# Values' product moved to the bank of u's transposes, which go ahead of up; queries' split alone in its bank; second norm's activation later

## What was changed

The upper half of `wabs` is split into two quarters: `fbank` (u's transposes) and `obank`, which from stage 6 on (`pv_early` false) takes the values' product, and in which h's transposes go too. TensorE does u's and h's transposes before up and no longer after it, and waits there for the copies of the last values' product; the values' product in turn waits for ScalarE's copies of u's and h's transposes of the same step, and is at the same place in steps with and without the queries' split. `abank` is left to the split, to the maxima and to the attention's transposes. The second subtraction of the split moves behind the fourth pair of score matmuls, and its last copy to the end of ScalarE's step. ScalarE takes the first exponential ahead of the weights' absolute values, h's copy directly after u's, and the second norm's activation after the fourth exponential.

```diff
--- before.py
+++ after.py
@@ -155,9 +155,9 @@
         up_ps = ps("up_ps", [P, IB])
         abank = ps("abank", [P, 512])
         wabs = ps("wabs", [P, CH])
-        down_ps, fbank = wabs[:, 0:E], wabs[:, 512:1024]
+        down_ps, obank = wabs[:, 0:E], wabs[:, 512:768]
         abank_bf = abank[:, :].bitcast(BF16)
-        fbank_bf = fbank.bitcast(BF16)
+        fbank_bf, hbank_bf = wabs[:, 768:1024].bitcast(BF16), obank.bitcast(BF16)
         wbank = [gate_ps[:, :].bitcast(BF16), up_ps[:, :].bitcast(BF16)]
 
 
@@ -245,6 +245,7 @@
         out_done = sem("out_done")
         out_stored = sem("out_stored")
         abank_read = sem("abank_read")
+        o_copied = sem("o_copied")
         fbank_read = sem("fbank_read")
         w_loaded = [sem(f"w_loaded{i}") for i in range(3)]
 
@@ -298,11 +299,16 @@
                     return [("o", 4 * b + 2 * half + c) for c in range(NC)]
             return [None, None]
 
-        def in_q(uses):
-            return uses[0] is not None and uses[0][0] == "q"
+        def in_q(s):
+            uses, g = extra_uses(s), stage(s, LAG_PV)
+            return uses[0] is not None and uses[0][0] == "q" and g is not None and pv_early(g)
+        def pv_early(g):
+            return g + LAG_PV <= W_STEPS[-1] + 2
 
         s_bank, s_before, in_bank = {}, {}, {}
         for s in range(FIRST, LAST):
@@ -318,10 +324,12 @@
         a_order, f_order = [], []
         for s in range(FIRST, LAST):
             extra = extra_uses(s)
-            a_order += [extra[0], ("pv", stage(s, LAG_PV)), extra[1]]
+            g = stage(s, LAG_PV)
+            a_order += [extra[0], ("pv", g) if g is not None and pv_early(g) else None, extra[1]]
             f_order += [("u", stage(s, LAG_DOWN)), ("h", tile(s, LAG_HT))]
-        a_order = [use for use in a_order if use and use[1] is not None]
+        a_order = [use for use in a_order if use]
         f_order = [use for use in f_order if use[1] is not None]
+        EARLY = sum(use[0] == "pv" for use in a_order)
         a_read = {use: n + 1 for n, use in enumerate(a_order)}
         f_read = {use: n + 1 for n, use in enumerate(f_order)}
 
@@ -516,7 +524,10 @@
                     act.wait_ge(pv_done, g + 1)
                     if g >= KV:
                         act.wait_ge(o_transposed, 4 * (g // KV - 1) + 2 * (g % KV // 4) + 2)
-                    sc.activation(oT[:, g % KV, :], abank[:, 0:S], ACT.Copy).then_inc(abank_read, 1)
+                    if pv_early(g):
+                        sc.activation(oT[:, g % KV, :], abank[:, 0:S], ACT.Copy).then_inc(abank_read, 1)
+                    else:
+                        sc.activation(oT[:, g % KV, :], obank, ACT.Copy).then_inc(o_copied, 1)
 
             def extra(use):
 
@@ -537,6 +548,7 @@
                               ACT.Copy, scale=0.0, bias=1.0).then_inc(k_ones, 1)
             for s in range(FIRST, LAST):
                 uses = extra_uses(s)
+                exps(s, 0)
                 n = chunk(s, 1)
                 if n is not None:
                     act.wait_ge(w_norm, n + 1)
@@ -546,7 +558,6 @@
                     if n + 3 < NCHUNK:
                         act.wait_ge(w_max, n + 1)
                         load_weights(n + 3)
-                exps(s, 0)
                 v = stage(s, LAG_DOWN + 1)
                 if v is not None and v % NB == NB - 1 and v < STEPS - 1:
                     act.wait_ge(down_done, v + 1)
@@ -563,13 +574,20 @@
                 v = stage(s, LAG_DOWN)
                 if v is not None:
                     act.wait_ge(u_transposed, v + 1)
+                    if tile(s, LAG_HT) is not None:
+                        act.wait_ge(h_transposed, tile(s, LAG_HT) + 1)
                     if v >= 2:
                         act.wait_ge(down_done, v - 1)
                     sc.activation(uT[:, v % 2].rearrange("p c i -> p (c i)"), fbank_bf[:, 0:IB], ACT.Copy).then_inc(fbank_read, 1)
+                t = tile(s, LAG_HT)
+                if t is not None:
+                    act.wait_ge(h_transposed, t + 1)
+                    if t >= 2:
+                        act.wait_ge(up_ready, NB * (t - 1))
+                    sc.activation(hT[:, t % 2].rearrange("p c i -> p (c i)"), hbank_bf[:, 0:E], ACT.Copy).then_inc(fbank_read, 1)
                 q_term(uses[0], 1)
                 exps(s, 2)
-                q_term(uses[0], 2)
-                if not in_q(uses):
+                if not in_q(s):
                     attended(s)
                 n = chunk(s, 3)
                 if n is not None:
@@ -581,19 +599,14 @@
                     else:
                         sc.activation(wd[:, k % 2 * 8:k % 2 * 8 + 8, k // 2 * P:k // 2 * P + P],
                                       wbank[n % 2].rearrange("p (c i) -> p c i", c=8), ACT.Copy).then_inc(w_placed, 1)
+                exps(s, 3)
                 t = tile(s, LAG_LN2)
                 if t is not None:
                     act.wait_ge(l2_shift, t + 1)
                     act.wait_ge(y8_done, t)
                     sc.activation(y, xr[:, t // NC, t % NC], ACT.Identity, bias=shift2[:, :], scale=rstd2[:, :]).then_inc(l2_done, 1)
-                t = tile(s, LAG_HT)
-                if t is not None:
-                    act.wait_ge(h_transposed, t + 1)
-                    if t >= 2:
-                        act.wait_ge(up_ready, NB * (t - 1))
-                    sc.activation(hT[:, t % 2].rearrange("p c i -> p (c i)"), fbank_bf[:, 0:E], ACT.Copy).then_inc(fbank_read, 1)
-                exps(s, 3)
-                if in_q(uses):
+                q_term(uses[0], 2)
+                if in_q(s):
                     attended(s)
                 extra(uses[1])
                 b = early(s, LAG_LN)
@@ -858,7 +871,10 @@
                     last.then_inc(m_transposed, 1)
                 if kind == "o":
                     b, half, c = i // 4, i // 2 % 2, i % 2
-                    pe.wait_ge(abank_read, max(a_read[use] - 1, a_read["pv", KV * b + 4 * half + 3]))
+                    pe.wait_ge(abank_read, a_read[use] - 1)
+                    g = KV * b + 4 * half + 3
+                    if not pv_early(g):
+                        pe.wait_ge(o_copied, g + 1 - EARLY)
                     for j in range(4):
                         last = te.transpose(abank[:, j * P:j * P + P], oT[:, 4 * half + j, c * P:c * P + P], identf[:, :])
                     last.then_inc(o_transposed, 1)
@@ -878,12 +894,28 @@
                 if g is not None:
                     pe.wait_ge(exp_done, 4 * g + 4)
                     pe.wait_ge(va_set, NC * (g // KV + 1))
-                    pe.wait_ge(abank_read, a_read["pv", g] - 1)
+                    if pv_early(g):
+                        pe.wait_ge(abank_read, a_read["pv", g] - 1)
+                    else:
+                        pe.wait_ge(fbank_read, f_before(s + 1))
+                    if g == EARLY:
+                        pe.wait_ge(w_rounded, NCHUNK)
+                    if g > EARLY:
+                        pe.wait_ge(o_copied, g - EARLY)
+                    home = abank[:, 0:S] if pv_early(g) else obank
                     for tc in range(NC):
                         for j in range(G):
-                            last = te.matmul(abank[32 * j:32 * j + 32, 0:S], va[:, g // KV % 4, tc, g % KV, :],
+                            last = te.matmul(home[32 * j:32 * j + 32, :], va[:, g // KV % 4, tc, g % KV, :],
                                              pt[g % 2][:, tc, j * S:j * S + S], start=(tc == 0), stop=(tc == NC - 1))
                     last.then_inc(pv_done, 1)
+            def f_before(s):
+                return sum(stage(r, LAG_DOWN) is not None for r in range(FIRST, s)) + sum(tile(r, LAG_HT) is not None for r in range(FIRST, s))
+            def late_values(s):
+                return max(0, min(s - LAG_PV, STEPS) - EARLY)
 
             for s in range(FIRST, LAST):
                 uses = extra_uses(s)
@@ -901,34 +933,36 @@
                 extra(uses[0])
                 exp_scores(s, 1)
                 max_scores(s, 1)
+                vd = stage(s, LAG_DOWN)
+                if vd is not None:
+                    pe.wait_ge(uq_done, vd + 1)
+                    pe.wait_ge(fbank_read, f_before(s))
+                    pe.wait_ge(o_copied, late_values(s))
+                    for j in range(IB // P):
+                        last = te.transpose(fbank_bf[:, j * P:(j + 1) * P], uq[:, j * P:(j + 1) * P], ident[:, :])
+                    last.then_inc(u_transposed, 1)
+                tn = tile(s, LAG_HT)
+                if tn is not None:
+                    pe.wait_ge(yq_done, tn + 1)
+                    pe.wait_ge(fbank_read, f_before(s))
+                    pe.wait_ge(o_copied, late_values(s))
+                    for j in range(EC):
+                        last = te.transpose(hbank_bf[:, j * P:j * P + P], yq[:, j * P:j * P + P], ident[:, :])
+                    last.then_inc(h_transposed, 1)
                 if vf is not None:
```

(18 more changed lines are left out.)

## The program it belongs to

```python
def attention(q, k, v):             # q: 8 x 256 x 512, k = v = ctx: 8 x 256 x 128
    scores = einsum("bkgsd,bktd->bkgst", qh, kh) / sqrt(16)
    return einsum("bkgst,bktd->bkgsd", softmax(scores), vh)

x = x + attention(layernorm(x), ctx, ctx)
y = layernorm(x)
gate = q_act(y) @ q_w(w_gate).T     # 512 -> 2048
up = q_act(y) @ q_w(w_up).T
x = x + q_act(silu(gate) * up) @ q_w(w_down).T
```

## Where the time went without the edit

| | us |
|---|---|
| measured time, median of 3 runs | 603.73 (601.92 to 604.62) |
| the profiled execution's own time | 602.32 |
| its span in the profile | 600.2 |
| TensorE (PE) matmuls busy | 467.5 (78%) |
| VectorE (DVE) busy | 514.8 (86%) |
| ScalarE (ACT) busy | 366.1 (61%) |
| GpSimd (POOL) busy | 342.3 (57%) |
| granted TensorE clock, mean | 0.984 |

### One profiled run, no edit

The page is one execution under the profiler, slowest core; times in us unless marked ns, Lnnn a source line. Parts: engine busy times, 40 slices in busy tenths (PEclk is TensorE's granted clock), DMA queues, the critical chain, the costliest instruction groups (busy, mean ns, idle before and its releaser), DMA issues.

```text
span 600.2 us, 10496 instructions
## 1 busy us (share of the span) xinstructions
PE 467.5 (78%) x3344; PEld 236.8 (39%) x3344; DVE 514.8 (86%) x1001; ACT 366.1 (61%) x659; POOL 342.3 (57%) x380
## 2 busy tenths in 40 slices
PE   0426465477868789998998999899799989986675
PEld 0223233233433445454444545445454544442232
DVE  5997999998866599889979988999899887788784
ACT  7645443468758457765875776666566677743331
POOL 5785666555522076546555653745555476677664
PEclk9999999998899899999999999999999999999997
DMA  6496997523961933655191518138240000000000
GB/s 226 134 181 180 208 175 182 131 76 55 123 89 27 130 41 53 61 112 71 39 124 52 72 34 131 38 39 70 30 72 2 20 22 1 20 19 0 18 19 35
DMA packets 61877, 46.68 MB, mean 78 GB/s; under 512 B 3712, under 2 KB 52608, under 8 KB 61824
## 3 DMA queue, kind: packets, MB, share of 16 engines
q1 hardware_dynamic: 53264, 32.12, 34.6%
q10 hardware_dynamic: 8560, 13.90, 8.4%
HBM read 33.55 MB, written 12.06 MB: 76 GB/s over the span
## 4 chain that ended last, share of the span: by engine, by line
PE 37%; DVE 20%; issue 13%; POOL 11%; ACT 8%; DMA 7%; SPq 2%; ACTq 2%; POOLq 0%; DVEq 0%
PE abank L884 7%; DVE nm L643 6%; PE scores L816 5%; PE gate_ps L898 5%; PE wabs L940 5%; PE scores L834 5%; DMA kT<-q_scratch 5%; PE up_ps L907 4%; DVE wmax L619 3%; DVE ffn L697 3%; POOL ffn L408 2%; ACT pt L495 2%; POOL ffn L449 2%; ACTq L529 2%; DVE ffn L689 2%
## 5 line engine op out<-in xcount | busy, mean ns | idle before, releaser
L643 DVE TENSOR_REDUCE nm<-scores 128x2 f32<-128x512 f32 x256 | 173.0, 683 | 36.7 <-PE scores L816 35.6
L495 ACT ACTIVATE pt<-scores 128x512 f32<-128x512 f32 x256 | 150.5, 595 | 38.5 <-PE scores L834 35.8
L408 POOL TENSOR_TENSOR ffn<-ffn,u_inv 128x512 fp8e4<-128x512 f32 x64 | 67.1, 1049 | 119.9 <-DVE u_inv L629 119.3
L816 PE MATMUL scores<-kT,qT 96*128 96x256 bf16 x512 | 108.4, 301 | 32.4 <-ACT pt L495 24.2
L834 PE MATMUL scores<-qT,kT 99*128 99x512 bf16 x256 | 100.5, 393 | 2.4 <-DVE nm L643 2.1
L816 PEld LDWEIGHTS scores<-kT,qT 96*128 96x128 bf16 x512 | 49.9, 106 | 80.9 <-ACT pt L495 38.5
L449 POOL TENSOR_TENSOR ffn<-ffn,u_exp 128x512 bf16<-128x512 fp8e4 x64 | 67.0, 1048 | 23.8 <-DVE ffn L754 23.8
L417 POOL TENSOR_TENSOR ffn<-ffn,wscale 128x1024 bf16<-128x1024 bf16 x24 | 45.7, 1902 | 53.5 <-DVE ffn L703 53.5
L940 PE MATMUL wabs<-wT,ffn 128*128 128x512 bf16 x256 | 67.6, 387 | 10.3 <-ACT ffn L568 10.2
L884 PE MATMUL abank<-pt,va 128*32 128x256 f32 x1024 | 71.1, 397 | 1.4 <-ACT qTs L506 1.0
L907 PE MATMUL up_ps<-wT,ffn 128*128 128x512 bf16 x256 | 66.1, 380 | 4.9 <-DVE ffn L763 4.9
(11 more groups left out here) (82 smaller groups left out, 755.3 us busy)
## 6 DMA issues: line engine op xcount, KB each, us to landing
qT<-q_scratch SPq DMA_DIRECT2D x96, 128.0 KB, 5.7
q_scratch<-qTs SPq DMA_DIRECT2D x8, 960.0 KB, 9.5
xr<-in_x SPq DMA_DIRECT2D x8, 512.0 KB, 8.3
out<-xr SPq DMA_DIRECT2D x16, 256.0 KB, 2.3
xr<-in_L_ffn_w_gate ACTq DMA_DIRECT2D x6, 512.0 KB, 4.3
kT<-q_scratch SPq DMA_DIRECT2D x48, 64.0 KB, 6.7
xr<-in_L_ffn_w_up ACTq DMA_DIRECT2D x5, 512.0 KB, 7.8
xr<-in_L_ffn_w_down ACTq DMA_DIRECT2D x5, 512.0 KB, 5.5
```

Source lines behind the costliest of these rows:

```text
L408: gp.tensor_tensor(blocks(u8), blocks(u[v % 2]), spread(u_inv[:, :]), ALU.mult, saturate=False).then_inc(u8_done, 1)
L495: sc.activation(pt[g % 2][:, tc, hp * 512:hp * 512 + 512], s_bank["exp", 4 * g + n][:, :], ACT.Exp, scale=float(D) ** -0.5).then_inc(exp_d ...
L643: ve.tensor_reduce(nm[:, b % 2, c, h:h + 2], scores, AX.X, ALU.max, negate=True).then_inc(max_done, 1)
L816: last = te.matmul(s_bank["max", 4 * g + n][:, j * S:j * S + S], qT[b % 2][0:KROWS, G * kv + 2 * hp + j, c * P:c * P + P], kT[b % 3][0:KRO ...
```

## Forecast, written ahead of the run

TensorE was taken to set the pace from stage 6 on, VectorE close behind. Terms of 7 + 3 - 4 - 1 = 5 us less gave 598.7 us, between 591.5 and 606.

## Timing with the edit

Change in run time: +1.9%.

The changed kernel took 614.3 us (median of 4 runs, 609.59 to 617.38) against 603.74 us of the kernel before (601.92 to 604.62): the ratio is 1.0189, with a 95% interval of 1.0147 to 1.0232, so it is slower, by about 2%. The changed kernel's profiled execution, the quickest of its four, took 609.59 us with a span of 607.3 us; 600.2 us before. So the two traces show 7.1 us of loss, the medians 10.6 us.

The account below looks back on a forecast made before the run.

Parts of the forecast that it names:

- The bound: From stage 6 on, TensorE sets the pace (46.50 of 50 us busy), VectorE 45.41; at most about 4 us in 50 winnable.
- The split's wait: Second subtraction of the queries' split, before the values' product: its wait for ScalarE's copy goes, about 7 us won.
- The second norm's activation: Placed behind the fourth exponential it holds up score matmuls less: 3 us won of their 12.3 us waiting for exponentials.
- The new wait for the copies: Values' product: h's copy ends some 0.4 us late in 16 steps, about 6 us, 4 counted in the full pipeline.
- The clock: From stage 6 on, TensorE and VectorE were taken to run at the full granted clock.
- The slower case: Third exponential delayed, h's copy waits in every tile: about 1 us in each of 16 tiles, 609 us; chance of slower 0.16.

## Review

### Why the prediction was wrong

The change made the kernel 10.6 us slower (614.30 against 603.74 us); forecast were 5 us less. The main cause is that the values' product, a block of 16 matmuls in each step, was put behind new waits in two phases, the drain and the weights' phase. In the drain (steps 64 to 75, with exponentials and FFN but no maxima) it waits for ScalarE's copies of u's and h's transposes: 5.8 us in 8 waits, none before. In the weights' phase, where it still shares a bank with the queries' split, it waits for the split's last copy, which the change made later: 2.9 us in 3 waits, 0.3 us in one before. With these two put back (the product to its old bank in the drain, the split to its old places in the steps of the weights' phase) and all else as changed, the kernel took 604.0 us, beside 612.8 us of the changed one and 602.4 us of the kernel before on the same chip.

How the 8.8 us are shared between the two is open. The product put back in the drain alone gave 605.6, 612.7 and 613.0 us, which hardly tells it from the changed kernel. Steps 12 to 15, those of the split, took 30.2 us in the changed kernel's quickest execution, and 32.3 and 33.4 us in two other kernels with the later copy; in four kernels with the copy at its old place they took 27.8 to 28.8 us. So this part may cost more than the 2.1 us that the changed kernel's own trace shows.

Point by point:

- *The bound.* That TensorE sets the pace in the full pipeline (steps 26 to 63), with VectorE close behind, held. The step that failed is the next one: the sum was made from waits of the full pipeline alone (200 to 450 us), as though the change acted only there. It also acts on steps in which the product stays in the old bank, and on the drain, and neither was summed; even of the 6 us reckoned for late copies of h only the 4 us of the full pipeline entered. In these two places the change lost 2.1 us (steps 12 to 15) and 6.6 us (the drain).
- *The split's wait, 7 us to be won.* Where the product had moved, TensorE's waits for the split (5.2 us in 9 before, from 200 to 450 us) are gone, as forecast; that the time came down by as much is not shown. Missed were the three steps of the weights' phase: steps 12 to 15, which took 28.1 us, took 30.2 us, and 27.8 us once the split was back at its old place there.
- *The second norm's activation, 3 us.* The score matmuls' wait for exponentials fell from 12.3 to 6.2 us in the same stretch, twice the forecast. The part of the norm in it was not run alone.
- *The new wait for the copies, 4 us in the full pipeline, in the steps with h's transposes.* There it was 1.5 us, five times 0.3 us, all of it for u's copy and in the steps in which ScalarE issues the maxima's loads; the other steps show none. In the drain it was 5.8 us. That there are no maxima matmuls there to cover it fits, but was not tested apart. The twelve steps behind the last maximum took 71.7 us, not 65.2, and 67.6 us with both pieces put back, where the product no longer waits. So the wait was foreseen, but priced in the wrong phase and for the wrong copy.
- *The clock.* The sum took full clock for granted. In the changed kernel it fell to half (1.2 of 2.4 GHz) three times in the full pipeline, each time after TensorE had stood idle for about 1.3 us and then 0.3 us around the step in which ScalarE issues the maxima's loads (three DMA issues, 1.8 us of its queue, once per batch); there 3 us in a row have a granted clock of 0.50. With those loads on SyncE's queue no such stretch was left in that phase; the changed kernel won 9 to 11 us by it, the kernel before 5.4 us. So some 4 to 6 us more hung on that idle stretch in the changed kernel, of which the clock is a part. The kernel before has nearly the same idle time (1.58 us in one piece) without a fall. What goes with a fall in the traces is the second, short wait, the product's for u's copy: the changed kernel and the one with both pieces put back have it at five such steps each from 215 to 460 us, and the clock fell at six of these ten. Three kernels with those loads on ScalarE but the product in its old bank (the one before, the one with u's transposes moved alone, the changed one with the product back in all stages) show no fall at any of their fifteen. That the split of the idle time itself decides was not tested.
- *The slower case* was priced at 609 us, for late copies of h in every tile. That copies would hold up TensorE was right; that it would be h's in every tile was not: h's copy accounts for 1.5 us of the product's waits in the drain and for none in the full pipeline.

The full pipeline did gain: its 38 steps took 250.0 us and not 253.3, even with the falls of the clock, and with the loads on SyncE 244.1 us against 250.3. Which part of the change gained it is not shown, since u's transposes moved ahead of up alone, with bank, split and norm as before, took 249.9 us there. The gain was paid back ahead of it and behind it.

That order, a plausible culprit since up then waits for GpSimd, did not cost in sum for u's transposes: alone in the kernel before, it gave 600.3 us against 602.4 us (ratio 0.9972, 0.9951 to 0.9993). Two losses stay open. Steps 16 to 25 lost 2.5 us (64.0 against 61.5 us); they took 64.5 us with both pieces put back and 64.0 us with u's transposes moved alone, with a granted clock of 0.92, 0.90 and 0.89 against 0.97 before. And the drain with both pieces put back stayed 2.4 us longer than before: it has waits for GpSimd of 3.0 us at u's transposes and 2.9 us at h's, and h's ahead of up were not run alone.

Why must the product wait for a copy of other columns at all? The kernel's semaphores keep the whole bank: u's transposes, h's and the product share it, and in the trace the product starts 0.25 us after the end of u's copy (486.76 to 487.01 us). The Trainium skill's page "PSUM — Partial Sum Buffer", section "PSUM bank collisions raise a hardware error", says that TensorE's write and another engine's access to one bank and quadrant at a time is an error, at other columns of it too; no run here tried to overlap them. Of the clock, the Trainium skill's page "TensorE: Matmul & The Clock Gate", section "What's actually happening", says that half rate is the default and activity releases it; the falls behind idle stretches in these traces agree, though not every such stretch brought one.

### What to carry to other kernels

A buffer moved to a shared bank takes over all waits of that bank, so look at where the moved work was a filler for someone else's idle time: here the values' product filled TensorE's wait while ScalarE issued DMAs, until it had to wait for ScalarE too. Sum a change to a software pipeline over fill, full pipeline and drain separately, since a wait that is small in the middle can be bare at the ends (1.5 us here in the full pipeline, 5.8 us in the drain). When a fallback of the old scheme stays for some steps, check that the new order suits those steps as well.

### What the hardware showed unexpectedly

TensorE's clock fell around idle stretches of 1.3 to 2.0 us between busy ones: the granted clock was 0.50 in the 3 us behind one of 1.29 and 0.29 us, and 0.59 in the 4 us around the end of one of 1.99 us, where the same 16 matmuls took 1.94 us in place of 1.07. Idle stretches of 1.58 us in one piece brought no fall in the kernel before. Moving 1.8 us of DMA issues per batch from ScalarE's to SyncE's queue took 5.4 us off the kernel before.
